# A scan of eight groups and a feed-forward of eleven tiles, written out instead of looped

## The edit

The loops are replaced by Python loops that write every group and every tile out, so each engine's code has no branch and every wait has a constant count. The other edits drop the tests for a register in place of a number. The operations and their order on each engine are the same.

```diff
--- before.py
+++ after.py
@@ -236,7 +236,7 @@
         PRE_DST = [None] + [xch[0][:, i, :] for i in range(XT)] + [bc[:, 0, :], bc[:, 1, :]]
 
         def unit_raw_of(no):
-            if isinstance(no, int) and no <= PRE:
+            if no <= PRE:
                 return no % 2, no // 2 + 1
             return 0, no - (PRE + 1) // 2 + 1
 
@@ -267,10 +267,8 @@
                 eng.wait_ge(sem["y_sum"], 7 * hs + c)
 
         def groups(eng, group):
-            group(0, True, False)
-            with eng.Fori(1, GROUPS - 1) as g:
-                group(g, False, False)
-            group(GROUPS - 1, False, True)
+            for g in range(GROUPS):
+                group(g, g == 0, g == GROUPS - 1)
 
         def xt_low(dve, c):
             dve.wait_ge(sem["xt_h"], c + 1)
@@ -536,7 +534,7 @@
 
             def tanh_unit(k, dst):
                 act.wait_ge(sem["tap"], 3 * (k + 1))
-                if not (isinstance(k, int) and k == 0):
+                if k > 0:
                     act.wait_ge(sem["unit_done"], k)
                 act.activation(th_u[:, :], dst, ACT.Tanh).then_inc(sem["tanh_u"], 1)
 
@@ -999,7 +997,7 @@
                 if par == 0:
                     if copies is not None:
                         pe.wait_ge(sem["bc_copied"], copies)
-                    if not (isinstance(n, int) and n == 0):
+                    if n > 0:
                         pe.wait_ge(sem["gate_silu"], n)
                     pe.matmul(p_bg[:, 0:128], bc[:, 0, sl], bc[:, 1, sl], start=True, stop=True)
                     pe.transpose(p_bg[:, 128:256], bc[:, 0, sl], ident[:, :]).then_inc(sem["bg"], 1)
@@ -1164,18 +1162,14 @@
 
 
         def tiles(eng, tile):
-            tile(0, 0, 0)
-            tile(1, 1, 0)
-            with eng.Fori(1, (FT - 1) // 2) as m:
-                tile(2 * m, 0, m)
-                tile(2 * m + 1, 1, m)
-            tile(FT - 1, 0, (FT - 1) // 2)
+            for j in range(FT):
+                tile(j, j % 2, j // 2)
 
         def is_first(j):
-            return isinstance(j, int) and j == 0
+            return j == 0
 
         def is_last(j):
-            return isinstance(j, int) and j == FT - 1
+            return j == FT - 1
 
         def p_gate(p):
             return psum[:, 4 * p:4 * p + 2, :].rearrange("p b n -> p (b n)")
@@ -1195,7 +1189,7 @@
                     for u in range(2):
                         sp.wait_ge(main["unit_l"], NEXT + 2 * j + u - 1)
                         sp.dma_start(f_raw[u][:, :, :], w_unit[FFN_TILE + 2 * j + u, :, :, :]).then_inc(sem[f"f_in{u}"], 16)
-                if not (isinstance(j, int) and j < 2):
+                if j >= 2:
                     sp.wait_ge(sem["f_dl"], j - 1)
                 sp.dma_start(down_raw[p][:, :], w_down[:, j, :]).then_inc(sem[f"down{p}"], 16)
             tiles(sp, tile)
```

## What the kernel has to compute

```
x = x + layernorm(mamba(layernorm(x)))     # x: 1024 tokens x 512, f32
x = x + layernorm(ffn(layernorm(x)))

mamba: 128 heads of 64, 8 groups, state 128, chunks of 128 tokens
  proj = x @ in_proj_w.T                    # gate 8192, x/B/C 8192 + 2048, dt 128
  x,B,C = silu(causal conv of 4 taps);  dt = softplus(dt + bias)
  per chunk: M = (C B^T) * exp(segment sums);  Y_diag = M (x dt)
  states carried from chunk to chunk with decay;  Y_off = C state * decay
  y = rms_norm(Y_diag + Y_off + D x) * silu(gate);  out = y @ out_proj_w.T

ffn: 512 -> 1376 -> 512
  inter = trunc(clip(silu(gate) * up * 128, -128, 127))
  out = trunc(clip((inter @ w_down.T) * 128, -128, 127))
```

## Baseline

| | |
|---|---|
| measured time, median of 3 | 1934.9 us |
| profiled execution, its time | 1939.17 us |
| its span | 1937.4 us, granted clock 0.982 |
| PE busy | 1840.6 us (95%), 11560 matmuls |
| DVE busy | 1455.9 us (75%) |
| ACT busy | 988.6 us (51%) |
| POOL busy | 1208.3 us (62%) |
| PE busy, 500 to 707 us | 204.62 of 207.00 us |
| DMA, instruction queues | 1.67 MB and 0.67 MB |

### Profiler output for the unedited kernel

One profiled execution on the slowest core, in us unless ns is written; L12 is line 12 of the kernel. 1 busy time (PEld: TensorE's weight loads), 2 busy tenths in 40 slices (PEclk: granted clock), 3 DMA queues, 4 the chain that ended last, 5 costly groups with the idle time before them and its releaser, 6 DMA issues. The chain is left out here.

```text
span 1937.4 us, 33856 instructions
## 1 busy us (share of the span) xinstructions
PE 1840.6 (95%) x11560; PEld 1419.7 (73%) x11560; DVE 1455.9 (75%) x1751; ACT 988.6 (51%) x2216; POOL 1208.3 (62%) x947
## 2 busy tenths in 40 slices
PE   6599999999999999999999999999999999788996
PEld 5477777777777777777777777777777777566885
DVE  6877787777776776777677777777777777795778
ACT  5365555555555545555555455555555555432431
POOL 3485757667666667666757667666667766743533
PEclk9799999999999999999999999999999999988998
DMA  3322222122212222222222222212222223101211
GB/s 107 116 93 72 86 77 82 70 81 75 78 56 86 77 80 73 77 86 66 82 77 86 66 82 65 93 50 87 77 85 67 77 80 114 51 22 55 79 35 44
DMA packets 55546, 145.80 MB, mean 75 GB/s; under 512 B 11841, under 2 KB 17089, under 8 KB 51266
## 3 DMA queue, kind: packets, MB, share of 16 engines
q1 hardware_dynamic: 55362, 143.46, 22.4%
HBM read 138.03 MB, written 5.25 MB: 74 GB/s over the span
## 5 line engine op out<-in xcount | busy, mean ns | idle before, releaser
L711 DVE SCALAR_TENSOR_TENSOR xch<-psum,cw,xch 128x1023 f32<-128x1023 f32 x180 | 229.8, 1277 | 185.9 <-ACT xch L535 185.9
L557 ACT ACTIVATE abc<-abc,tabs 128x128 f32<-128x128 f32 x1024 | 312.7, 388 | 46.5 <-POOL abc L429 46.5
L964 PE MATMUL psum<-xt_h,unit_wh 128*128 128x512 f32 x656 | 259.8, 396 | 17.4 <-DVE bc L711 10.0
L964 PE MATMUL psum<-xt_h,unit_wl 128*128 128x512 f32 x656 | 258.5, 394 | 0.0
L964 PE MATMUL psum<-xt_l,unit_wh 128*128 128x512 f32 x656 | 258.4, 394 | 0.0
L479 POOL TENSOR_TENSOR xdec<-xtok,tabs 128x512 f32<-128x512 f32 x112 | 130.6, 1166 | 181.9 <-ACT xtok L562 181.9
L483 POOL TENSOR_TENSOR xdt<-xtok,tabs 128x512 f32<-128x512 f32 x128 | 183.8, 1436 | 82.6 <-ACT xtok L562 82.6
L895 DVE TENSOR_TENSOR abc<-abc,gb 128x1024 f32<-128x1024 f32 x128 | 182.6, 1426 | 41.7 <-ACT gb L565 20.4
L964 PE MATMUL psum<-out_wh,zt_h 128*128 128x512 f32 x512 | 213.5, 417 | 0.0
L964 PE MATMUL psum<-gate_wh,xt_h 128*128 128x512 f32 x512 | 212.6, 415 | 0.7 <-ACT gb L565 0.7
L1109 PEld LDWEIGHTS psum<-xdt,abc 128*64 128x64 f32 x4096 | 130.5, 138 | 100.3 <-issue 86.4
(11 more groups left out here) (172 smaller groups left out, 4135.8 us busy)
## 6 DMA issues: line engine op xcount, KB each, us to landing
abc<-acs_scratch SPq DMA_DIRECT2D x128, 512.0 KB, 3.8
unit_raw<-w_unit SPq DMA_DIRECT2D x79, 256.0 KB, 2.6
raw<-w_out SPq DMA_DIRECT2D x16, 1026.0 KB, 6.6
raw<-w_gate SPq DMA_DIRECT2D x16, 1024.0 KB, 4.9
f_raw<-w_unit SPq DMA_DIRECT2D x20, 256.0 KB, 2.6
down_raw<-w_down SPq DMA_DIRECT2D x11, 256.0 KB, 2.8
acc<-x SPq DMA_DIRECT2D x2, 1024.0 KB, 6.7
tables_scratch<-xch SPq DMA_DIRECT2D x1, 2048.0 KB, 10.3
```

The source lines that it names most:

```text
L557: last = act.activation(abc[c % 2][:, h, :], abc[c % 2][:, h, :], ACT.Exp, bias=tabs[half][:, 0, c, h:h + 1])
L711: dve.scalar_tensor_tensor(dst[:, j:TOK], prod[:, 0:TOK - j], w[:, 3 - j:4 - j], dst[:, j:TOK], ALU.mult, ALU.add).then_inc(sem["tap"], 1)
L964: mm = pe.matmul(dst, a, b, start=(i == 0), stop=(i == n - 1))
```

## On the chip

The edit saved 0.74% of the run time.

The written-out kernel takes 1921.35 us (median of four, 1920.25 to 1922.28) against 1935.64 us before (four, 1934.87 to 1936.64): ratio 0.9926, 95% interval 0.9908 to 0.9943.

What follows compares the result with a forecast made beforehand. TensorE was taken to bound the kernel in the scan. From 1934.9 us, 4.5 to 5.6 for the branches back was subtracted, giving about 1929.5 us; range 1926.5 to 1933.0.

Steps and rivals of the forecast that it cites:

- The branch back: End of each pass of the scan's loop: five branches stop TensorE, so removing them saves 4.5 to 5.6 us.
- VectorE's own stops were hidden: Scan's loop: VectorE's five idle stops, 17.4 us in all, lie hidden behind TensorE.
- the feed-forward gives nothing: Feed-forward gate and up matmuls: TensorE idles only 1.9 us, so writing out eleven tiles gives about nothing.
- closed inside the groups already: Inside the scan's groups: constant waits in place of register sums spare the sequencers work, but gain only 0 to 2 us.
- The strongest way to the other side: Seven groups: longer straight code stops TensorE for instructions, two 1.2 us stops each, about 1946 us; chance of slower 0.05.

## Looking back

### Why the prediction was right on the branch and wrong on the size

The loop on the scan had two costs, and the forecast counted the smaller one. The main cause of the 14.3 us is the larger: operands whose address came from a register, some 10 of the 16.3 us by which the trace's six groups got shorter; the branch back is the other 6.

- **The branch back, forecast at 4.5 to 5.6 us, was right, if a little low.** The forecast read five stops of TensorE, and a group's period 1.12 us longer with a branch back. With TensorE's stream alone written out and all other engines left in their loop, six groups went from 1243.7 to 1237.6 us, 6.1 in all or 1.2 for each of five branches, and the kernel from 1936.06 to 1931.67.
- **That VectorE's own stops were hidden was right.** In that same kernel VectorE still stood idle five times at its branch back, 13.4 us, and no group was longer for it.
- **That the feed-forward gives nothing was right.** Its gate and up matmuls took 116.8 us before and 116.7 after.
- **That TensorE's stream is "closed inside the groups already", with 0 to 2 us allowed for it, was the step that failed.** Some 10 us lay there: six groups are 16.3 us shorter, and 6.1 of that is the branch. The forecast took the one period without a branch back, 206.35 us, for the pace of the work; written out it is 204.6. The profile before showed part of the loss, as TensorE's 19 waits, 8.2 us, for ScalarE's copy of the tokens, and that row stands neither in the forecast's rows nor in its sum. After, there is one such wait, 1.9 us.
- **What the lost 10 us were: an operand's address from a register, not the counts.** VectorE's convolution taps and ScalarE's first product read their weights at a column that the loop worked out from the group. In the last chain of a group VectorE's tap began 0.54 us after ScalarE's product, in most others 0.18, written out 0.03 in each. The chain goes on over tanh and exponentials to the copy of the tokens, and TensorE waits for that copy in the three steps of a group's second half that have no projection of 128 channels: 9.83 us for two of them, written out 9.49, and 9.34 for the third, written out 8.68. With the loop kept in two passes of three groups and only that column held constant (so that groups 2 to 6 use the weights of group 1), the kernel went from 1931.59 to 1921.20 us, within the spread the time of the kernel with no loop at all, while every count still came from a register.
- **The strongest way to the other side did not come.** It had the longer straight code keep TensorE waiting for instructions, for about 1946 us. Written out, TensorE and VectorE have no idle time left in the scan with nothing to wait for, where they had 4.5 and 17.4 us.
- **The spread.** The trace gives 16.3 us for six groups and the medians give 14.3. The kernels' profiled executions differ by up to 2.2 us from the last copy of B and C to the feed-forward (223.3 to 225.4), nearly all of it code that is written out in every one, and by up to 4.7 us ahead of the first copy (290.0 to 294.6); why was not tried.

The Trainium skill, on the page Perfetto Trace Analysis in its section Sequencer Loop, says that an operation is pushed into its engine's queue and waits there for its semaphore, while a control instruction is executed by the sequencer. The trace agrees as far as it goes: a tap that carries its own wait begins 0.03 us after it is released.

### What to carry to other kernels

In a loop, look at what its variable addresses as well as at its branch: an operation with an operand at a column from a register started late at every handover here, and it cost where that operation stands in a chain that the bounding engine waits for. Holding the address constant there gave the time of full unrolling, 1921.2 us against 1921.4, with a loop of two passes still on every engine. That kernel read the wrong weights in groups 2 to 6; one that puts each group's weights into a fixed place, and what the copy for it would cost, was not tried. And before taking a period for the pace of the work, add up the bounding engine's waits for other engines in the same body: if operations in that chain take an address from the loop's register, part of the waits can belong to the loop.

### What was not expected of the hardware

- An operation with an address from a register began about 0.15 us later on VectorE (0.18 us after its release in place of 0.03) and 0.15 to 0.21 later on ScalarE (0.25 us after the unit's last matmul, written out 0.10 or 0.04); one whose count alone comes from a register began 0.03 to 0.04 us after its release, in the loop as in the written-out kernel (the tanh at 492.03 in the kernel before, with the last tap's end at 492.00). In the trace the register operation of a unit's first tap carries the wait: it starts 0.04 us after the release, mostly takes 0.09, and the tap begins 0.05 after it. With the column fixed the wait rides on the tap itself and that register operation falls away.
- In the first group of a pass VectorE's first tap at the second half's chunk 6 was later still: 0.54 us after the product in groups 1 and 4 of the kernel with two passes of three groups, 0.18 in the others. In the kernel before each pass is one group, so it has these 0.35 us six times; they are gone with the fixed column. Why only there stays open.
- The branch back stops TensorE for 1.2 us in the scan and not visibly in the feed-forward. The trace of the kernel before has the branches themselves, on the sequencer that feeds TensorE (ns min/median/max, first and last start), in the scan and in the feed-forward; the last of each, which leaves the loop, is the shortest:

```profile
L271 PEldq COMPARE_BRANCH  x6: 83/3654/4012, 501.5 to 1538.8; - x6
L1169 PEldq COMPARE_BRANCH  x4: 83/222/240, 1799.0 to 1864.3; - x4
```

In the scan the five that go back take 3.4 to 4.0 us. The first begins at 501.47 and ends at 505.48, and the output matmuls ahead of it run until 504.52; so most of it is hidden, and the 1.2 us are what is left. VectorE's branches take 0.06 us each, though it stood idle up to 4.2 us behind them; why was not tried. The Trainium skill, Advanced Engine Details and Errata, Control Flow Timing, gives about 108 ns for a compare-and-branch, which is not what TensorE's show in either loop; the measurement decides. The same page, ISA Cache, states 128 KB on TensorE and 256 instructions in 16 KB. By that, as an estimate that takes each record between two branches back for one instruction, a pass of the scan with some 2830 would be 181 KB and not fit, and a pass of the feed-forward with 202 would be 13 KB and stay. No run here shows the cache itself; and size alone makes no stop, as the written-out scan is longer still and has none.
